# Attention block on eight cores: a rebuilt opening with filler matmuls, and three pieces of VectorE work moved to GpSimd and TensorE

**Profiler page.** The page is one execution under the profiler, slowest core; times in us unless marked ns, Lnnn a source line. Parts: engine busy times, 40 slices in busy tenths (PEclk is TensorE's granted clock), DMA queues, the critical chain, the costliest instruction groups (busy, mean ns, idle before and its releaser), DMA issues.

```text
span 296.7 us, 6375 instructions; the slowest of 8 cores (292.1 to 296.7 us)
## 1 busy us (share of the span) xinstructions
PE 273.2 (92%) x2091; PEld 124.8 (42%) x2091; DVE 253.2 (85%) x784; ACT 202.0 (68%) x419; POOL 118.6 (40%) x161
## 2 busy tenths in 40 slices
PE   0797988899999999999999999999999998999995
PEld 0775442544543244424432234343333422554574
DVE  5636898999999999999999999999998999145792
ACT  2123326578379888698798898997878796787321
POOL 4140205334952462428043087351130345347631
PEclk9999789999999999999999999999999999999999
DMA  6905825605436141452533462314124131002004
GB/s 135 316 20 156 258 59 182 159 4 152 127 108 143 59 143 44 117 136 86 144 101 71 112 198 84 113 40 116 53 68 133 38 109 38 19 23 93 0 2 141
DMA packets 29461, 30.41 MB, mean 103 GB/s; under 512 B 7028, under 2 KB 24436, under 8 KB 29428
## 3 DMA queue, kind: packets, MB, share of 16 engines
q1 hardware_dynamic: 28404, 29.21, 34.2%
q10 hardware_dynamic: 1024, 0.79, 0.8%
HBM read 17.55 MB, written 10.60 MB: 95 GB/s over the span
## 4 chain that ended last, share of the span: by engine, by line
PE 49%; DVE 32%; issue 8%; DMA 5%; ACT 2%; POOL 1%; ACTq 1%; SPq 1%; DVEq 0%; POOLq 0%
PE ps_out L706 13%; DVE scratch L1141 13%; PE ps_exp L675 9%; DVE mx_low L1148 9%; PE ps_max L656 7%; PE ps_max L756 6%; DMA o_rden<-reciprocals 2%; DMA hT_c<-in_wmod 2%; PE ps_exp L747 2%; ACT probs L976 2%; PE ps_exp L734 2%; PE ps_exp L717 1%; PE ps_max L789 1%; DVE o_num L1274 1%; PE ps_exp L878 1%
## 5 line engine op out<-in xcount | busy, mean ns | idle before, releaser
L976 ACT ACTIVATE probs<-ps_exp 128x512 f32<-128x512 f32 (+2 forms) x320 | 157.0, 560 | 26.8 <-PE ps_exp L675 24.7
L1141 DVE CUSTOM_DVE_ANT_0 scratch<-ps_max,causal 128x128 bf16<-128x128 f32 (+3 forms) x256 | 109.6, 485 | 3.8 <-PE ps_max L656 3.6
L706 PE MATMUL ps_out<-probs,v_ones 128*32 128x512 f32 (+3 forms) x768 | 77.9, 484 | 0.2 <-ACT o_raw L990 0.2
L1148 DVE TENSOR_REDUCE mx_low<-ps_max 128x2 f32<-128x1024 f32 x64 | 76.1, 1216 | 1.2 <-PE ps_max L656 0.8
L675 PE MATMUL ps_exp<-q_stack,k_stack 64*128 64x512 f16 (+3 forms) x384 | 75.6, 329 | 1.3 <-ACT probs L976 0.5
L656 PE MATMUL ps_max<-k_stack,q_stack 62*128 62x512 f16 (+3 forms) x384 | 66.5, 332 | 5.1 <-DVE mx L1141 3.4
L1393 POOL TENSOR_SCALAR_AFFINE_SELECT probs<-probs 128x512 f32<-128x512 f32 x64 | 41.4, 653 | 69.6 <-ACT probs L976 69.6
L675 PEld LDWEIGHTS ps_exp<-q_stack,k_stack 64*128 64x128 f16 x384 | 24.3, 94 | 58.2 <-ACT probs L976 41.9
L656 PEld LDWEIGHTS ps_max<-k_stack,q_stack 62*128 62x128 f16 x384 | 19.0, 94 | 36.2 <-DVE mx L1141 14.7
L706 PEld LDWEIGHTS ps_out<-probs,v_ones 128*32 128x32 f32 x768 | 16.6, 108 | 25.0 <-issue 18.5
L1427 POOL TENSOR_TENSOR stage<-stage 128x512 f16<-128x512 f32 x12 | 14.1, 1176 | 25.3 <-ACT stage L1068 25.3
(11 more groups left out here) (118 smaller groups left out, 295.4 us busy)
## 6 DMA issues: line engine op xcount, KB each, us to landing
qk_parts<-stage SPq DMA_DIRECT2D x36, 128.0 KB, 2.5
outputs<-o_raw SPq DMA_DIRECT2D x14, 256.0 KB, 2.4
xa<-in_x SPq DMA_DIRECT2D x6, 512.0 KB, 5.7
q_stack<-qk_parts SPq DMA_DIRECT2D x12, 192.0 KB, 3.5
k_stack<-qk_parts SPq DMA_DIRECT2D x12, 192.0 KB, 3.5
w<-in_w SPq DMA_DIRECT2D x2, 1024.0 KB, 7.2
o_num<-outputs SPq DMA_DIRECT2D x14, 128.0 KB
o_rden<-reciprocals SPq DMA_DIRECT2D x14, 128.0 KB
```

The source lines that it names most:

```text
L706: last = nc.tensor.matmul(bank[32 * h:32 * h + 32, first:end], v_ones[:, b, j, at:at + 32], probs[:, n % RING, h, first - HALF + width:end ...
L976: nc.scalar.activation(probs[:, n % RING, at:4:2, 0:width] if heads > 1 else probs[:, n % RING, at, 0:width], act_bank("E", i)[:, 0:heads ...
L1141: ins = nc.vector.tensor_tensor_reduce(scratch[:, first // 2, x, at:at + width], ps_max[:, first + x, at:at + width], causal[:, HALF - wid ...
L1148: nc.vector.tensor_reduce(mx_low[:, p % 2, :, evens[0], t], ps_max[:, first:first + 2, 0:width], AX_X, ALU.max).then_inc(dve_read, 1)
```

**Old kernel.**

| What | Value |
| --- | --- |
| Time, median of 3 runs (range) | 298.77 us (297.84 to 299.10) |
| The profiled execution's own time | 298.39 us |
| Its span on the slowest core (core 1) | 296.7 us |
| Spans of the eight cores | 292.1 to 296.7 us |
| TensorE busy | 273.2 us, 92% |
| VectorE busy | 253.2 us, 85% |
| ScalarE busy | 202.0 us, 68% |
| GpSimd busy | 118.6 us, 40% |
| Mean granted TensorE clock, core 1 and the others | 0.988; 0.993 to 0.994 |
| VectorE, low part of the maxima (L1164) | 16 instructions, 4.5 us |
| VectorE, bias terms of the feed forward (L1271, L1274) | 8 instructions, 5.4 us |
| VectorE, clamp of the gates (L1286, L1288, L1291) | 6 instructions, 5.0 us |
| GpSimd, mask of the diagonal blocks (L1393) | 64 instructions, 41.4 us |

**Task.**

```python
mod = silu(c) @ wmod                       # six vectors of 256 for each batch element
sa, ca, ga, sb, cb, gb = mod               # shift, scale, gate of attention and of feed forward
ga = (2 * (ga >= 0) - 1) * maximum(abs(ga), 0.25)     # the clamp of the gates; gb likewise
h = layernorm(x) * (1 + ca) + sa
q, k, v = h @ WQ.T, h @ WK.T, h @ WV.T     # split in 16 heads
s = where(causal, q @ k.T / 4, -1e9)
e = exp(s - max(s))                        # the maxima of the rows
x = x + ga * ((e / sum(e)) @ v) @ WO.T
h = layernorm(x) * (1 + cb) + sb
x = x + gb * ((h @ W1.T + b1) @ W2.T + b2) # no activation between: W1, W2 are multiplied beforehand
```

**Change tried.**

- Opening, TensorE: 16 filler matmuls on zeros right away, 6 more once the first row statistics exist, 2 behind the modulation, 3 (before: 4) ahead of the projections; the first transposes go in two pairs of tiles, each as soon as it is normalised; the early projections take 512 columns at once instead of twice 256. Between the first maxima units 2 to 9, 2 fillers stand ahead of each unit, and unit 2 waits for all early splits.
- Opening, loads: the 4 loads of the first keys and the 4 of the first queries are divided between the queues of SyncE and ScalarE, the key loads of the second two heads on SyncE's. Four of the six weight splits go ahead of the early low parts on VectorE.
- The split of the maxima (16 times) goes from VectorE (2 instructions) to GpSimd (3 instructions). Joining the two halves' maxima stays on VectorE.
- The clamp of the gates (2 times) goes from VectorE (3 instructions) to GpSimd (4 instructions).
- The feed forward's bias: before, VectorE summed b1 times W2 over 8 tiles and TensorE summed over the partitions with one matmul; after, GpSimd repeats b1 along the columns once and TensorE does 8 f32 matmuls of 256 columns.
- The order strings of all five engines are written anew; only the first line of TensorE's is shown.

```diff
 PE_ORDER = """
-aaGNMMvMMvMMvNvrmNEENqqNEENqqNEqqNEEVrNEENvvNMEEGMEEMEVEEMEMVEENvvVrENEEMqqMEEVEENEMVEEMEVVrENEE
...
+GvMNavMaMNMvNMvrNmMNEEqqNEEMqqqqEENVrEENEMvvNEMEGMEENEEVENEEMVVrMEEvvNEENqqMEEVEEMENVEEMEVVrENEE
...
+FILLED_UNITS = range(2, 10)
...
+        b1_rep = o_num[:, 1].rearrange("p h s -> p (h s)").rearrange("p (k q) -> p k q", k=KT)
...
+        HEADS_OF_PASS = [(e, x) for e in range(2) for x in range(2)]
...
-            load_query(0)
+            load_first(sp, 0, 0, HEADS_OF_PASS[:3])
+            load_first(sp, 0, 1, HEADS_OF_PASS[2:])
...
+            def transpose_first(pair):
+                pe.wait_ge(a_normed, pair + 1)
+                for dh in range(DH):
+                    for t in (2 * pair, 2 * pair + 1):
+                        last = nc.tensor.transpose(aT_bank(dh)[:, P * t:P * t + P], xa[:, 0, t, dh:D:DH], ident[:, :])
+                    if pair == 1:
+                        last.then_inc(aT_ps, 1)
             def transpose_a(i):
                 half, dh = divmod(i, 2)
                 pe.wait_ge(a_normed, 2 * half + 2)
-                if half == 0:
-                    transpose_rows(xa[:, 0], slice(dh, D, DH), aT_bank(i)).then_inc(aT_ps, 1)
-                else:
-                    take_act_bank("a", i)
-                    transpose_rows(xa[:, half % 2], slice(dh, D, DH), aT_bank(i)).then_inc(act_filled, 1)
+                take_act_bank("a", i)
+                transpose_rows(xa[:, half % 2], slice(dh, D, DH), aT_bank(i)).then_inc(act_filled, 1)
             def project_early(i):
                 m, oh = i % 2, i // 2
-                pe.wait_ge(aT_ev, 2)
-                for cols in (half_rows(0), half_rows(1)):
-                    for dh in range(DH):
-                        last = nc.tensor.matmul(qk_bank(i)[:, cols], w_whole[:, m, dh, P * oh:P * oh + P],
-                                                hT_first[:, dh, cols], start=(dh == 0), stop=(dh == DH - 1))
+                for dh in range(DH):
+                    if i == 0:
+                        pe.wait_ge(aT_ev, dh + 1)
+                    last = nc.tensor.matmul(qk_bank(i), w_whole[:, m, dh, P * oh:P * oh + P], hT_first[:, dh, :],
+                                            start=(dh == 0), stop=(dh == DH - 1))
                 last.then_inc(qk_ps, 1)
...
             def ff_bias():
-                pe.wait_ge(bias_step, KT + 1)
+                pe.wait_ge(w12_loaded, 32)
+                pe.wait_ge(b1_repeated, 1)
                 take_dve_banks("b", 0)
-                nc.tensor.matmul(dve_bank("b", 0)[:, 0:D], ones, bias_terms, start=True, stop=True).then_inc(dve_filled, 1)
+                for kt in range(KT):
+                    last = nc.tensor.matmul(dve_bank("b", 0)[:, 0:D], b1_rep[:, kt, :], w12[:, 1, kt, :],
+                                            start=(kt == 0), stop=(kt == KT - 1))
+                last.then_inc(dve_filled, 1)
             def keep_clock_up(count, bank, weights, columns):
@@ -905,19 +917,31 @@
             short = (w_split[:, 0, 0, 0, 0:P], w_split[:, 0, 0].rearrange("p h n -> p (h n)"))
+            zeros = (scratch[:, 0, 0, 0:P], scratch[:, 0, 0, :])
+            pe.wait_ge(warm_ready, 1)
+            keep_clock_up(16, ps_out[:, :], *zeros)
+            pe.wait_ge(a_stats, 1)
+            keep_clock_up(6, ps_out[:, :], *zeros)
             pe.wait_ge(moda_loaded, 16)
             pe.wait_ge(silu_step, 3)
             modulation(0)
+            keep_clock_up(2, ps_out[:, :], *zeros)
             pe.wait_ge(consts_ready, 2)
-            for i in range(2):
-                transpose_a(i)
-            pe.wait_ge(warm_ready, 1)
-            keep_clock_up(4, ps_out[:, :], scratch[:, 0, 0, 0:P], scratch[:, 0, 0, :])
+            for pair in range(2):
+                transpose_first(pair)
+            keep_clock_up(3, ps_out[:, :], *zeros)
             pe.wait_ge(qkw_loaded, 32)
             for i in range(EARLY_CHUNKS):
                 project_early(i)
+            values_begun = False
             for job, item, piece in PE_JOBS:
+                if job in "MN" and item in FILLED_UNITS and not values_begun:
+                    if item == FILLED_UNITS[0]:
+                        pe.wait_ge(early_low, EARLY_CHUNKS)
+                        pe.wait_ge(w_hi, 1)
+                    keep_clock_up(2, ps_out[:, :], *short)
+                values_begun = values_begun or job == "V"
...
-            for i in range(EARLY_CHUNKS):
+            high_part(0)
+            load_first(act, 0, 0, HEADS_OF_PASS[3:])
+            high_part(1)
+            load_first(act, 0, 1, HEADS_OF_PASS[:2])
+            for i in range(2, EARLY_CHUNKS):
                 high_part(i)
-                if i == 1:
-                    load_first(act, 0, 1)
...
-            def split_maxima(p):
-                b, c, g = pass_at(p)
+            def join_maxima(i):
+                p = 8 * (i // 4) + 4 + i % 4
                 dve.wait_ge(dve_read, read_by_dve("M", MAX_END[p] - 1))
-                if c:
-                    nc.vector.tensor_tensor(mx[:, p % 2], mx[:, p % 2], mx_low[:, p % 2], ALU.max).then_inc(mx_joined, 1)
-                    dve.wait_ge(mx_joined, 4 * b + g + 1)
-                if p >= 2:
-                    dve.wait_ge(act_filled, filled_for_act("r", p - 2))
-                whole = mx[:, p % 2].rearrange("p x e t -> p (x e t)")
-                nc.vector.tensor_scalar(nmax[:, p % 2, 0, :], whole, -1.0 / MAX_UNIT, None, ALU.mult
-                                        ).then_inc(nmax_step, 1)
-                dve.wait_ge(nmax_step, 2 * p + 1)
-                nc.vector.scalar_tensor_tensor(out=nmax[:, p % 2, 1, :], in0=whole, scalar=-1.0 / MAX_UNIT,
-                                               in1=nmax[:, p % 2, 0, :], op0=ALU.mult, op1=ALU.subtract
-                                               ).then_inc(nmax_step, 1)
+                nc.vector.tensor_tensor(mx[:, p % 2], mx[:, p % 2], mx_low[:, p % 2], ALU.max).then_inc(mx_joined, 1)
...
-            def bias_term(kt):
-                if kt == 0:
-                    dve.wait_ge(b_loaded, 32)
-                    dve.wait_ge(w12_loaded, 32)
-                    ins = nc.vector.tensor_scalar(bias_terms, w12[:, 1, 0, :], b1_sb[:, 0:1], None, ALU.mult)
-                else:
-                    dve.wait_ge(bias_step, kt + 1)
-                    ins = nc.vector.scalar_tensor_tensor(out=bias_terms, in0=w12[:, 1, kt, :], scalar=b1_sb[:, kt:kt + 1],
-                                                         in1=bias_terms, op0=ALU.mult, op1=ALU.add)
-                ins.then_inc(bias_step, 1)
-            def clamp_gates(b, step):
-                g = gates[:, b, :]
-                if step == 0:
-                    dve.wait_ge(act_read, read_by_act("G", b))
-                if b + step > 0:
-                    dve.wait_ge(gate_step, 3 * b + step)
-                if step == 0:
-                    ins = nc.vector.tensor_scalar(gate_sign[:, :], g, 0.0, 0.5, ALU.is_ge, ALU.subtract)
-                elif step == 1:
-                    ins = nc.vector.scalar_tensor_tensor(out=g, in0=gate_sign[:, :], scalar=4.0, in1=g,
-                                                         op0=ALU.mult, op1=ALU.mult)
-                else:
-                    ins = nc.vector.scalar_tensor_tensor(out=g, in0=g, scalar=0.5, in1=gate_sign[:, :],
-                                                         op0=ALU.max, op1=ALU.mult)
-                ins.then_inc(gate_step, 1)
...
                 nc.vector.memset(v_ones[:, b, :, HEADS * VW:], 0.0).then_inc(ones_ready, 1)
-            nc.vector.memset(ones, 1.0).then_inc(bias_step, 1)
-            start_norm_a(1)
-            for i in range(2):
-                low_part(i)
+            for i in (0, 1, 3, 4):
+                split_weights(i)
+            low_part(0)
+            for t in range(2):
+                row_stats(0, 1, t)
+            low_part(1)
+            for t in range(2, HT):
+                row_stats(0, 1, t)
+            norm_mean_var(0, 1)
+            low_part(2)
             finish_norm_a(1)
-            for i in range(2, 4):
-                low_part(i)
+            low_part(3)
...
+            def split_maxima(p):
+                b, c, g = pass_at(p)
+                if c:
+                    pool.wait_ge(mx_joined, 4 * b + g + 1)
+                else:
+                    pool.wait_ge(dve_read, read_by_dve("M", MAX_END[p] - 1))
+                whole = mx[:, p % 2].rearrange("p x e t -> p (x e t)")
+                nc.gpsimd.tensor_scalar(whole, whole, -1.0 / MAX_UNIT, 0.0, ALU.mult, ALU.add).then_inc(nmax_step, 1)
+                pool.wait_ge(nmax_step, 3 * p + 1)
+                if p >= 2:
+                    pool.wait_ge(act_filled, filled_for_act("r", p - 2))
+                nc.gpsimd.tensor_copy(nmax[:, p % 2, 0, :], whole).then_inc(nmax_step, 1)
+                pool.wait_ge(nmax_step, 3 * p + 2)
```

(97 more changed lines are left out.)

**Effect.** Faster: a run takes 0.93% less time than it did.

| What | Before | Changed |
| --- | --- | --- |
| Median of 10 executions (range) | 298.53 us (297.84 to 299.34) | 296.26 us (294.13 to 297.69) |
| Ratio, with its 95% interval | | 0.9907 (0.9883 to 0.9932) |
| The profiled execution's own time, and its slowest span | 298.39 and 296.7 us | 295.72 and 294.0 us |
| Mean over executions of the median core's span | 294.3 us (17) | 291.4 us (9) |
| TensorE, VectorE, ScalarE, GpSimd busy | 273.2, 253.2, 202.0, 118.6 us | 281.2, 240.7, 203.2, 140.6 us |

The changed kernel is faster by 0.93%, that is 2.8 us; 4.5 us were forecast. Executions in which the cores of one die ran several per cent longer at a lower granted clock (one of the changed kernel, 330.91 us) are left out of the ranges, the ratios and the means of spans.

The account below looks back on a forecast made before the run. TensorE and VectorE together were taken to bound the kernel behind the opening. Opening 3 us and middle 1.5 us, with the end unchanged, made 4.5 us off 298.8: 294.3 us, range 290.5 to 299.0.

Parts of the forecast that it names:

- That TensorE and VectorE bound the kernel together: From 60 to 180 us VectorE is busy 118.5 us of 120, TensorE 117.1; relieving VectorE returns only TensorE's idle time.
- Opening, 3 us: Before the first scores: modulation, fillers, transposes and projections, and divided key loads save time, less new fillers; scores 3 us earlier.
- The terms for the fillers, for transposes and projections and for the divided loads: In the opening: 1 us off fillers, 1 us off transposes and projections, 1 us by dividing key loads over two queues.
- Middle, 5 us back from idle time and clock: From 30 to 180 us: about 5 of 9.6 us of TensorE idle time and low clock return; 1.5 us net.
- The share given to the clock: From 30 to 60 us: TensorE's clock of 0.89 costs some 3 us, counted within the 9.6 us.
- Bias on TensorE, 3.5 us against: In the middle: 8 f32 matmuls of 256 columns, two passes of 0.25 us each, add 4 us less the old 0.5.
- The end, no change: From 240 us: a chain of TensorE work and loads that the change doesn't shorten.
- The other side, splits of maxima held up in GpSimd's queue: Splits wait behind masks, 1 us lost in half of 16 passes; with bias matmuls about 302 us; chance of slower 0.12.

**Why the prediction was right in sign and too high in size.**

The main cause of the measured 2.8 us (298.53 to 296.26 us, ratio 0.9907) is the work taken off VectorE, the maxima's split and the early part of the gates' clamp above all. The warmer opening comes second, and the eight bias matmuls, moved to TensorE, took some 3 us of the gain away again. With the split of the maxima put back on VectorE alone the whole gain was gone (299.20 us, 3.4 us more by the ratios). With seven bias terms and two thirds of the clamp left out of the kernel before, and nothing put in their place, 3.3 us came back (295.07 us). The opening, put alone in the kernel before with TensorE's first jobs in an order that fits it, gave 1.7 us (296.70 us). Seven of the eight bias matmuls left out of the changed kernel gave 4.1 us more (291.95 us), with 2 us of uncertainty to either side. In one profiled execution of each kernel the changed one leads by 5.6 us at the end of the third pass, in equal work. At the end of the same two it leads by 4.1 us, so behind the third pass it lost 1.5 us, and the bias matmuls, 2.7 us at their place, stand there.

- **That TensorE and VectorE bound the kernel together, so that relief of VectorE returns only TensorE's idle time.** Right in kind, but what a piece is worth depends on where it stands. With 7.5 us of VectorE's work left out of the kernel before, 3.3 us came back. At the end of the third pass it led by 3.8 us with only some 2.2 us of the work left out by then; the 5.3 us left out behind that added 0.9 us up to the sixth pass and nothing later. The splits of the maxima, put back on VectorE in the changed kernel, cost 1.2 us up to the third pass and 4.5 us up to the thirteenth. TensorE's idle time from 30 to 60 us in the changed kernel, 0.95 us instead of 3.7, is no proof of it, as 3.6 us of fillers fill that stretch.
- **Opening, 3 us.** Too high: this term was mis-sized. Over the eight cores the first maximum starts 2.0 us earlier, and the opening with its order is worth 1.7 us. The modulation came down by 1.4 us on the profiled core, as estimated (1.5), but it began later, at 8.8 us instead of 8.3 by the medians over the cores, in five of the eight because the fillers were not done when its weights were there (in the kernel without early fillers the weights had landed at 8.6 us, so a part of the 0.5 us is the load). On the profiled core it was the load that landed later (7.94 us instead of 7.14). What the forecast did not see is that the normalisation of the next tiles came to stand beside memsets of GpSimd and took 2.19 to 2.62 us in every core instead of 1.38. Without the early fillers the changed kernel took 297.66 us, 1.4 us more, and the modulation 3.55 us again. That they buy clock is so shown. The Trainium skill, page "TensorE: Matmul & The Clock Gate", section "What's actually happening", says that the throttled clock is the default state and that activity releases it; the trace agrees, with 0.43 us for a filler in the kernel before, where TensorE was idle until the weights had landed, and with 2.17 us for the modulation behind 22 fillers instead of 3.57. The terms for the fillers, for transposes and projections and for the divided loads were not isolated.
- **Middle, 5 us back from idle time and clock.** Nearly right in size: from the first maximum to the copy of pass 15 the kernel before took 233.9 us and the changed one 232.9 us, and without seven bias matmuls it took 229.4 us, so relief and new order gave about 4.5 us. The share given to the clock did not come: its mean from 30 to 60 us stayed at 0.89 on the slowest core and 0.94 on the median one, in spite of the fillers between the first maxima. The 3 us set down for it were read from the slowest core; at 0.94 it is some 1.8 us of 30, an estimate.
- **Bias on TensorE, 3.5 us against.** About right: the eight took 3.45 us in the chain of waits, and leaving out seven gave 2.7 us at the place itself, 3.4 us on the median core and 4.1 us by the ratios. What was missed is how little the other side of this exchange is worth. In the kernel before, seven bias terms, 4.7 us of VectorE, stood between 119.3 and 143.8 us, and with them and a part of the clamp left out the lead grew by 0.9 us from the third pass to the sixth. So this one of the three moves cost more than it gave, by some 2 us as an estimate from 2.7 and 0.9; it was not put back alone.
- **The end, no change.** Right as far as is shown. Behind the copy of pass 15 the profiles show 34.2 and 33.1 us, but the changed order has by then one more of the 16 pieces of feed forward done (1.0 us each, from 16.2 us for all) and three more pieces of second scores, which can account for the 1.1 us.
- **The other side, splits of maxima held up in GpSimd's queue.** It did not come: each of the three instructions takes 0.20 to 0.22 us on GpSimd, and with the split on VectorE the kernel was slower. The three GpSimd instructions were estimated at 1 us a pass and took 0.62 us busy.

The parts do not add up exactly. Opening 1.7, split 3.4, and 3.3 for 7.5 of the 10.4 us of bias terms and clamp, less 4.1 for the matmuls, make 4.3 us, and 2.8 were measured. The intervals of the single terms are 1 to 2 us to either side, so the gap is not clear of noise. How much the rewritten orders cost or give by themselves was not tried.

**What to carry to other kernels.**

Where two engines are both nearly full, price a move by what it adds to the fuller one, at the place where it stands. Here eight f32 matmuls cost 3 to 4 us in a stretch where the VectorE work that they replaced was worth 0.9 us, while 16 small splits moved to an engine that is 40% busy were worth 3.4 us. Ask of each piece what waits for it and when it runs, and not only how long it lasts. A faster opening is worth nothing until the fixed order behind it fits: with the old order it made the kernel 3.1 us slower, with the first eighteen letters of TensorE's order changed (and ScalarE's to match) 1.7 us faster. A lead between two orders is to be read only where both have done the same work.

**What the runs showed of the hardware that was not expected.**

Small instructions of VectorE between SBUF tiles can take many times their usual time beside GpSimd. In the kernel before (core 1), the first instruction of the split took 166 to 1786 ns with a median of 175. VectorE of the kernel before, at the longest one:

```profile
49.60 0.28 DVE L1141 CUSTOM_DVE_ANT_0 scratch<-ps_max,causal 128x128 bf16<-128x128 f32 x1
49.82 1.79 DVE L1161 TENSOR_SCALAR nmax<-mx 128x16 f16<-128x16 f32 x1
51.64 0.17 DVE L1164 SCALAR_TENSOR_TENSOR nmax<-mx,nmax 128x16 f16<-128x16 f32 x1
```

GpSimd of the same core at that time:

```profile
49.52 1.16 POOL L1427 TENSOR_TENSOR stage<-stage 128x512 f16<-128x512 f32 x1
50.62 0.95 POOL L1519 MEMSET k_stack<- 128x1024 f32 x1
```

The instruction ends at 51.61 us, with the second GpSimd instruction (51.57 us). In the changed kernel the four normalisations at 23.83 us on core 3 took 2.61 us instead of 1.38 (2.19 to 2.62 us over the cores, and 1.38 in each core before); one of them, of 1.24 us instead of 0.41, ended at 25.39 us, just behind a GpSimd memset that ended at 25.25 us. The maxima themselves, which read PSUM, kept their 485 and 484 ns. The Trainium skill, page "SBUF — State Buffer", section "SBUF: two separate sides", says that VectorE and GpSimd share one pair of SBUF ports as an exclusive lock, held for a whole instruction; the trace agrees with 1.79 us for an instruction of 0.175 us. So what was moved here off VectorE was also work that GpSimd could hold up there: of the 5.1 us that the 16 first instructions took, one took 1.79. No run isolates how much of the gain that is.

The fillers between the first maxima did not hold the clock. Before the change the slowest core shows a granted clock of 0.57 from 42 to 46 us; with it the slowest core shows 0.61 from 38 to 42 us, with TensorE busy for 3.17 of the 4 us, and 0.54 from 42 to 46 us. The last of these fillers ended at 38.8 us there, and no run leaves them out alone, so what the clock would be without them is open. In the opening put alone in the kernel before it was 0.54 from 26 to 30 us, behind 10 us in which TensorE was busy for 5.22 us.
